# Loading row tiles over 128 partitions in one DMA instead of 112 and 13 rows in two

## What was changed

Tiles 0 to 3 of x and `y_in`, and all tiles of the dense logits in both layers, are loaded as 128 rows in one DMA. Three rows of the next tile (or, for the last logits tile, of the padding behind the matrix) land in partitions 125 to 127, which nothing reads: the buffers are declared with 128 partitions, and views of the first 125 are used as before. Tile 4 of x and `y_in`, which has no rows behind it, stays in two parts, and so do all stores, the second load of x ahead of the expert stage and the two lookup tables.

```diff
+ROW_PARTS = (((0, 128),),) * 4 + (PARTS,)
...
-            ("de", [P, DE_SLOTS, N], F32), ("dl_b", [P, N * 8], F32), ("dl_a", [P, N * 8], F32), ("dl_c", [P, N * 8], F32),
+            ("de", [P, DE_SLOTS, N], F32), ("dl_b", [128, N * 8], F32), ("dl_a", [128, N * 8], F32), ("dl_c", [128, N * 8], F32),
...
-        dl1 = (dl_a, dl_b, dl_c)
+        dl1_all = (dl_a, dl_b, dl_c)
+        dl1 = tuple(v[0:P, :] for v in dl1_all)
...
-        cell_rows = [dense_logits[l][0:N * N, :].rearrange("(t p s) h -> t p (s h)", t=T, p=P) for l in range(2)]
+        cell_rows = [[dense_logits[l][t * P * N:(t * P + 128) * N, :].rearrange("(p s) h -> p (s h)", p=128) for t in range(T)]
+                     for l in range(2)]
...
-                for a, b in PARTS:
-                    sp.dma_start(b1[a:b, t, :], x[t * P + a:t * P + b, :]).then_inc(x_loaded[t], 16)
+                for a, b in ROW_PARTS[t]:
+                    sp.dma_start(b1_all[a:b, t, :], x[t * P + a:t * P + b, :]).then_inc(x_loaded[t], 16)
...
-                        for a, b in PARTS:
-                            sp.dma_start(dl2[a:b, c, :], cell_rows[l][c][a:b, :]).then_inc(dl_loaded[l][c], 16)
+                        sp.dma_start(dl2_all[:, c, :], cell_rows[l][c]).then_inc(dl_loaded[l][c], 16)
                         continue
                     if c == 1:
-                        sp.wait_ge(dl_loaded[l][0], 16 * len(PARTS))
+                        sp.wait_ge(dl_loaded[l][0], 16)
                     if c >= 3:
                         sp.wait_ge(exp_ready[l], (c - 2) * HL[l])
-                    for a, b in PARTS:
-                        sp.dma_start(dl1[c % 3][a:b, :], cell_rows[l][c][a:b, :]).then_inc(dl_loaded[l][c % 3], 16)
+                    sp.dma_start(dl1_all[c % 3][:, :], cell_rows[l][c]).then_inc(dl_loaded[l][c % 3], 16)
...
-                for a, b in PARTS:
-                    sp.dma_start(y_in[a:b, t, :, :], y_rows[2 * P * t:2 * P * (t + 1), :]
-                                 .rearrange("(p j) d -> p j d", j=2)[a:b, :, :]).then_inc(y_loaded[t], 16)
+                for a, b in ROW_PARTS[t]:
+                    sp.dma_start(y_in_all[a:b, t, :, :], y_rows[2 * (P * t + a):2 * (P * t + b), :]
+                                 .rearrange("(p j) d -> p j d", j=2)).then_inc(y_loaded[t], 16)
...
-                        dve.wait_ge(dl_loaded[l][c % 3], 16 * len(PARTS) * (c // 3 + 1))
+                        dve.wait_ge(dl_loaded[l][c % 3], 16 * (c // 3 + 1))
```

More of the change, by code:

```diff
@@ L214, in build @@
             ("under_neg", [P, 6 * KC * HALF + T * DX], F32), ("neg", [128, NEG_W], F32)])
-        dl2, dpt2, elu_o2, elu_m2 = zone([
-            ("dl2", [P, T, N], F32), ("dpt2", [P, 4 * N], F32), ("elu_o2", [P, D], F32), ("elu_m2", [P, D], F32)])
+        dl2_all, dpt2, elu_o2, elu_m2 = zone([
+            ("dl2", [128, T, N], F32), ("dpt2", [P, 4 * N], F32), ("elu_o2", [P, D], F32), ("elu_m2", [P, D], F32)])
         _, gnn, _, xf = zone([
@@ L226, in build @@
                               ("silu", [128, 2, TP], F32)])
-        (y_in,) = zone([("y_in", [P, T, 2, D], F32)])
+        (y_in_all,) = zone([("y_in", [128, T, 2, D], F32)])
+        dl2, y_in = dl2_all[0:P], y_in_all[0:P]
         raws = [eraw[:, 0, :], eraw[:, 1, :], eraw[:, 2, :], raw3[:, :], raw4[:, :], raw5[:, :]]
         sb("zone_c", [128, 6 * 6 * INTER + 3 * PIECE + 2 * TP - T * D], F32)
-        b1 = sb("b1", [P, T, D], F32)
+        b1_all = sb("b1", [128, T, D], F32)
+        b1 = b1_all[0:P]
         ps = ctx.enter_context(nc.psum_tensor("ps", [128, 8, 512], F32))
@@ L986, in _ @@
                 if t < T:
-                    dve.wait_ge(x_loaded[t], 16 * len(PARTS))
+                    dve.wait_ge(x_loaded[t], 16 * len(ROW_PARTS[t]))
                     ln_stats(t, b1[:, t, :])
@@ L1155, in maxima @@
                 def maxima(c):
-                    dve.wait_ge(dl_loaded[l][c], 16 * len(PARTS))
+                    dve.wait_ge(dl_loaded[l][c], 16)
                     after(dve.tensor_reduce(mxv[:, c, 0:1], dl2[:, c:c + 1, :], AX.X, ALU.max))
@@ L1494, in _ @@
             for t in range(T):
-                dve.wait_ge(y_loaded[t], 16 * len(PARTS))
+                dve.wait_ge(y_loaded[t], 16 * len(ROW_PARTS[t]))
                 for j in range(2):
```

## What the kernel has to compute

```python
xn = _layernorm(x, axis=-1)
x = x + _L0_gnn_ref(xn, src, dst, ...) + _L0_mix_ref(xn[None], ...)[0]
x = x + _L0_ffn_ref(_layernorm(x, axis=-1)[None], ...)[0]

# in _L0_gnn_ref, for each of two layers (8 heads, then 1), 10,625 edges:
logits = jnp.einsum('ehd,hd->eh', jax.nn.leaky_relu(fs[src] + fd[dst], 0.2), attn)
m = jax.ops.segment_max(logits, dst, num_segments=N)
ex = jnp.exp(logits - m[dst])
alpha = ex / jax.ops.segment_sum(ex, dst, num_segments=N)[dst]
out = jax.ops.segment_sum(alpha[:, :, None] * fs[src], dst, num_segments=N)
# in _L0_ffn_ref: a shared expert, and for each row the two best of 8 routed ones
y = jnp.einsum('tei,edi,te->td', h, w2, cw)
```

## Where the time went without the edit

| | before |
|---|---|
| time, median of 3 runs | 1366.78 us (1365.81 to 1372.26) |
| profiled execution, its own time | 1363.64 us |
| its span in the trace | 1361.6 us |
| busy: PE / PEld / DVE | 1045.2 / 866.3 / 937.9 us |
| busy: ACT / POOL | 606.1 / 577.1 us |
| moved by DMA | 289.48 MB, mean 213 GB/s |
| chain that ended last, its DMA share | 8% |

### Profiler output for the unedited kernel

One profiled execution on the slowest core, in us unless ns is written; L12 is line 12 of the kernel. 1 busy time (PEld: TensorE's weight loads), 2 busy tenths in 40 slices (PEclk: granted clock), 3 DMA queues, 4 the chain that ended last, 5 costly groups with the idle time before them and its releaser, 6 DMA issues.

```text
span 1361.6 us, 16327 instructions
## 1 busy us (share of the span) xinstructions
PE 1045.2 (77%) x5539; PEld 866.3 (64%) x5539; DVE 937.9 (69%) x1818; ACT 606.1 (45%) x820; POOL 577.1 (42%) x581
## 2 busy tenths in 40 slices
PE   5975555455551787998999999919897998999981
PEld 4973333333331777996787877707656997888871
DVE  6539888888884898544454554474457656999993
ACT  4106555555553898100434344410145125777770
POOL 1026777777771000014777777776100001333330
PEclk9998777877776788997799999957996899999996
DMA  9956777777776650357777677868303027999986
GB/s 327 377 178 190 209 211 206 209 209 209 205 210 154 170 141 1 104 155 225 229 234 240 203 228 204 270 182 224 118 1 126 7 100 315 400 399 405 403 332 192
DMA packets 84843, 289.48 MB, mean 213 GB/s; under 512 B 15970, under 2 KB 37768, under 8 KB 84149
## 3 DMA queue, kind: packets, MB, share of 16 engines
q0 software_dynamic: 34464, 143.72, 34.7%
q1 hardware_dynamic: 46822, 130.71, 28.3%
q10 hardware_dynamic: 3488, 14.16, 2.6%
HBM read 256.92 MB, written 31.62 MB: 212 GB/s over the span
## 4 chain that ended last, share of the span: by engine, by line
PE 37%; POOL 29%; issue 12%; DVE 10%; DMA 8%; ACT 3%; SPq 0%; DVEq 0%; POOLq 0%; ACTq 0%
POOL ring_s L583 10%; PE ps L1506 10%; PE ps L1507 10%; PE ps L1508 10%; POOL dense_logits L595 10%; POOL ring_d L589 9%; DMA ring_d<-table_dst,dst_i 4%; PE ps L1603 3%; PE ps L1587 1%; PE ps L1537 1%; DMA dl_b<-dense_logits 1%; DMA y_in<-y_rows 1%; DMA dl_a<-dense_logits 1%; ACT de L752 1%; PE ps L1760 1%
## 5 line engine op out<-in xcount | busy, mean ns | idle before, releaser
L583 POOL DMA_INDIRECT ring_s<-table_src,src_i x168 | 172.8, 1028 | 322.9 <-DVE fd_stage L971 256.2
L1566 PE MATMUL ps<-hot_s,hot_d 128*125 128x512 f16 (+1 forms) x840 | 174.9, 371 | 146.6 <-ACT hot_d L714 139.4
L1566 PEld LDWEIGHTS ps<-hot_s,hot_d 128*125 128x125 f16 x840 | 112.0, 173 | 209.7 <-DVE hot_s L1052 153.3
L589 POOL DMA_INDIRECT ring_d<-table_dst,dst_i x168 | 162.3, 966 | 76.6 <-issue 50.6
L595 POOL DMA_INDIRECT dense_logits<-logits,cell_i x168 | 170.3, 1013 | 56.1 <-issue 50.3
L1099 DVE SCALAR_TENSOR_TENSOR ring_d<-ring_s,ps 128x768 f32<-128x768 f32 x84 | 80.1, 953 | 142.1 <-DMA ring_d<-table_dst,dst_i 141.8
L723 ACT COPY ps<-ring_d 128x480 f32<-128x480 f32 x84 | 47.3, 563 | 176.5 <-DMA ring_d<-table_dst,dst_i 166.2
L1506 PE MATMUL ps<-wp,at 128*125 128x384 f32 x300 | 106.6, 355 | 11.4 <-issue 4.4
L623 POOL COPY gather_i<-lst 128x1 int32 (+1 forms) x16 | 7.4, 463 | 234.4 <-DVE lst L1426 142.7
L1507 PE MATMUL ps<-wp,at 128*125 128x384 f32 x300 | 104.3, 348 | 0.0
L1508 PE MATMUL ps<-wp,at 128*125 128x384 f32 x300 | 104.2, 347 | 0.0
(11 more groups left out here) (257 smaller groups left out, 2563.7 us busy)
## 6 DMA issues: line engine op xcount, KB each, us to landing
eraw<-in_moe_w_dram SPq DMA_DIRECT2D x50, 768.0 KB, 6.7
raw<-in_moe_w_dram SPq DMA_DIRECT2D x44, 768.0 KB, 7.3
dense_logits<-neg ACTq DMA_DIRECT2D x1, 12288.0 KB, 41.1
mix_w<-in_qkv_wT_dram SPq DMA_DIRECT2D x18, 384.0 KB, 6.0
dl_a<-dense_logits SPq DMA_DIRECT2D x2, 2187.5 KB
dl_b<-dense_logits SPq DMA_DIRECT2D x2, 2187.5 KB
y_in<-y_rows SPq DMA_DIRECT2D x5, 672.0 KB
ring_s<-table_src,src_i POOLq DMA_INDIRECT x168, 4.3
```

The lines of the kernel that those rows point to most:

```text
L583: pool.indirect_dma_start(out=ring_s[p, j, 0:WL[l]], out_offset=None, in_=table_src[l], in_offset=bass.IndirectOffsetOnAxis(ap=src_i[p, t: ...
L589: pool.indirect_dma_start(out=ring_d[p, j, 0:WL[l]], out_offset=None, in_=table_dst[l], in_offset=bass.IndirectOffsetOnAxis(ap=dst_i[p, t: ...
L1566: last = pe.matmul(ps[0:P, b, o:o + s1 - s0], hot_d[:, j, c * P:(c + 1) * P], hot_s[:, j, s0:s1], start=start and (n <= 5 or n == 9), stop ...
```

## Timing with the edit

The kernel now needs 0.91% less time.

| | before | after |
|---|---|---|
| time, median of 12 runs each | 1366.3 us (1360.05 to 1376.76) | 1355.58 us (1349.78 to 1358.63) |
| ratio, after to before | | 0.9909, 95% interval 0.9889 to 0.9929 |
| profiled execution, its own time | 1363.64 us | 1358.63 us |
| its span | 1361.6 us | 1356.6 us |
| chain that ended last, DMA share | 8% | 6% |

The kernel is 0.91% faster, 12.4 us of 1366.3 by the ratio (9.7 to 15.2 us by its interval); the two medians lie 10.7 us apart.

The account below looks back on a forecast made before the run. Where the change acts, loads that everything waits for were taken to bound the kernel. Savings of 3 (first logits tile), 3 (second), 2 (y_in), 1 (x) and nothing (layer 2's logits) sum to 9 us: 1358 us, range 1350 to 1365.5.

Parts of the forecast that it names:

- The rate: Changed loads: the even split over all partitions brings 297 and 261 GB/s towards the 128-row weight loads' 400 GB/s.
- The first logits tile: Layer 1, after the last edge is scattered: transfer takes 6.4 us instead of some 9 to 10, saving about 3 us.
- The second tile: Layer 1's second logits tile: VectorE's 3.98 us idle ahead of its maximum mostly goes, about 3 us.
- y_in: Expert-row adds at the end: shorter waits and a sooner first tile, about 3 us less the stores' share, so 2 us.
- x: At the start, layer norm of tile 1 waits 1.21 us for its x rows; saving 1 us.
- Layer 2's logits: Second layer's dense logits are in long before use, so their faster load saves nothing.
- the size: Whole kernel: about four fifths of the full effect counted, sum 9 us, to 1358 us.
- The strongest way to the other side: Changed loads: row length and mixed traffic set the rate; only issues go, about 1365 us; no separate chance given.

## Afterwards

### Why the prediction was right in direction and range, and too small in its terms

The main cause is the rate of loads for which the compute engines stand still. DMAs that cover all 128 partitions moved 383 to 420 GB/s; the same tiles in 112 and 13 rows moved 235 to 280 GB/s, with the queues about as busy. Undoing this one property undid the gain: with 128 rows loaded as 112 and 16, the kernel took 1.0019 of the time before (0.9998 to 1.0041), and with two DMAs a tile that each cover 128 partitions and half of the columns it took 0.9921 (0.9893 to 0.9949). What the faster loads are worth was shown by halves: layer 1's logits alone gave 7.4 us (4.0 to 10.6), all the other loads 5.7 us (2.1 to 9.4), and the whole change 12.4 us (9.7 to 15.2).

- **The rate, inferred from stretches of 128-row weight loads at 400 GB/s beside 112-row stretches at 261 to 297: right.** The prediction left open whether row length, source or store traffic was behind it. The column halves exclude row length: rows of some 10 KB moved 397 GB/s and rows of 20 KB 383. The source excludes itself, since the logits come from the same DRAM tensor in each kernel. Store traffic is excluded for the logits: during the first tile's load the traces hold no packets but its own.
- **The first logits tile, put at 3 us: 3.7 us** (12.90 to 9.21 us from issue to VectorE's first maximum). The prediction took the transfer as 9 to 10 us before and 6.4 us after, near the rate of the stretches' middle; at the 261 to 297 GB/s that it read, 2.5 MB would take 8.4 to 9.6 us. From the first row to the last the transfer lasted 11.3 and 7.8 us, 3.5 us less, so it runs below that rate at its ends, before and after.
- **The second tile, put at 3 us: 4.1 us.** The idle time of 3.98 us ahead of VectorE's maximum went entirely: in the kernel after, VectorE comes to the second tile straight from its work on the first.
- **y_in, put at 2 us: 3.4 us** (22.03 to 18.62 us from the first issue to the end). The first add came 0.9 us sooner after the first issue (5.21 to 4.35 us), and the waits ahead of the other tiles' adds fell from 3.6 to 1.6 us in sum. The prediction took off too much for the stores. Of the 1.6 us, 1.38 are for the last tile, which stays in 112 and 13 rows and is loaded beside the first stores; which of the two holds it was not separated.
- **x, put at 1 us: 0.8 to 1.7 us.** The first store to the second table started that much sooner than before (92.66 us) in the three traces of kernels that load x over 128 partitions (91.10, 90.99 and 91.86), and 0.2 to 0.4 us sooner in the three that load it in 112 and 13, 112 and 16 or 64 and 64 rows.
- **Layer 2's logits, put at nothing: right.** In the kernel after they are issued at 964.3 us and land within 6.0 us; VectorE takes the first maximum at 975.5, 11.2 us behind the issue as in the kernel before, and directly behind its other work.
- **The step that failed is the size.** The forecast was 9 us, to 1358 us; the change gave 12.4 us by the ratio (1355.58 us in the median). The prediction counted about four fifths of the full effect, since the cause of the slow rate was not known, and took 1 us off y_in for the stores. Three terms were too small, by 0.7 us for the first tile, 1.1 for the second and 1.4 for y_in. The full effect came in the second tile (3 counted of 3.98 idle) and y_in; in the first tile it was the length of the transfer, above, that was read too short.
- **The strongest way to the other side, that row length and mixed traffic set the rate, so that only the second issue would go and the time be 1365 us: refuted** by the column halves and by the first tile, which is loaded without other traffic. The second DMA by itself cost nothing that can be measured: 8.80 us for the first tile in two column halves, 9.21 us in one DMA.

Why do 112 rows move less? Loading the first tile as 64 and 64 rows moved 216 GB/s at a busy share of 1.04, and the kernel was 5.7 us slower than before (2.7 to 8.7). The column halves, which have as many DMAs of the same size but all partitions in each, moved 397 GB/s. So it is not the size or the number of DMAs: what is left is how the rows of one DMA cover the partitions. The Trainium skill, page "SBUF — State Buffer", section "Door 1: The DMA port swizzle", says that DMA bandwidth depends on how many of SBUF's 16 ports the partitions reach, and lists partitions 0 to 63 on eight of them and 64 to 127 on the other eight; the measured 216 GB/s, a little over half of the 383 and 397 for all 128 partitions on this tile, agrees with that. The queues were busy because each transfer lasted longer: one row of 20,000 bytes took 744 ns (median of the first tile) with 128 rows in a DMA, 1571 with 64 and 64 rows and 1264 with 112 and 13. For 112 rows the cause stays open: they are seven eighths of 128, but moved only 249 GB/s (with 16 more) and 263 (with 13 more). No trace here shows which queue wrote which row, and how many rows a DMA has was not varied apart from which partitions they reach.

### What to carry to other kernels

A tile that is loaded in row parts and sits on a wait is worth padding to 128 rows in one DMA by reading on into the next rows, if the source has them and nothing reads the extra partitions: 2.4% more bytes came with a rate some 45 to 65% higher here (383 to 420 GB/s over 235 to 280, place by place). One DMA of 125 rows, without padding, was not run. If a load must be split, split it by columns over all partitions and not by rows: 397 GB/s here, beside 249 and 216 for the two splits of 128 rows. A busy share near 1.0 of the DMA queues does not say that they move what they can (216 GB/s at 1.04, 420 at 1.01): compare GB/s with a stretch of the same kernel that does better, and price only the waits behind which everything stands.

### What the runs showed of the hardware that was not expected

An even split by rows can be worse than an uneven one: 64 and 64 rows took 14.75 us for the first logits tile, 112 and 16 rows 14.05, and 112 and 13 rows 12.90 to 13.12 in two kernels.

Unchanged stretches moved by more than a term of the forecast. From TensorE's idle time ahead of the second layer's products to the last scatter of expert rows the profiled execution of the kernel after was 8.4 us longer. Of these, 2.8 us lie ahead of the store of the second layer's table (77.6 us before, 80.4 after, from that idle time), and there the granted clock differs. Two stretches of the kernel before, then of the kernel after, which hold the same restart behind an idle time of 2.9 us (us, busy by engine, granted clock, DMA share, GB/s):

```profile
560.00:570.00 10.00, 7.09 (x32) 6.80 (x31) 5.25 (x6) 1.77 (x2) 0.00 (x0) 0.83 0.37 120
570.00:580.00 10.00, 10.00 (x59) 10.00 (x59) 7.04 (x10) 0.47 (x1) 0.00 (x0) 1.00 0.25 77
```
```profile
550.00:560.00 10.00, 7.09 (x28) 6.80 (x27) 5.27 (x6) 1.62 (x1) 0.00 (x0) 0.71 0.36 120
560.00:570.00 10.00, 10.00 (x56) 10.00 (x56) 6.07 (x8) 2.13 (x1) 0.00 (x0) 0.95 0.13 38
```

TensorE is busy for the same time in both, but was granted 0.83 and 1.00 of full speed in the first pair and 0.71 and 0.95 in the second, a longer part at the lower of its two levels (1.2 and 2.4 GHz), and did 91 matmuls in the first and 84 in the second. The 77.6 us of the kernel before were 76.8 us with 64 and 64 rows and with only layer 1's logits changed, and the 80.4 us of the kernel after were 80.4 to 80.5 us with 112 and 16 rows, in column halves and with all but layer 1's logits changed; as 112 and 16 rows gave none of the gain, the 2.8 us are no clear mark of the faster loads. Another 5.0 us lie between that store and the issue of layer 2's logits (349.0 us before, 354.0 after), so the faster loads of those logits cannot be behind them; it took 354.0 to 355.8 us in the three kernels that load x, y_in and layer 2's logits over all 128 partitions, and 349.0 to 351.8 in the other four. The runs do not show why.
